# Slot attention scan: operands per head group, and another order of the work on GpSimd, VectorE and TensorE

## Chip, cores and metric

One Trainium2 chip, one core. The metric is the device time of one execution in microseconds (us): the median of the runs shown.

## What is computed

A model of four layers over x of shape (2, 512, 256) in float32: a gated slot attention ("A"), a transformer block with causal attention and a mixture of experts ("B"), a full attention with 16 small heads ("C"), and block B again ("D"). Each adds its result to x. The change is in A alone. Cut to what matters, for each of its 16 heads (key size 128, 128 slots):

```python
# q, k, v, w = silu(short_conv(layernorm(x) @ W)); w is l2-normalised; g = log decay per slot; beta per head
def step(carry, xs):
    Sk, Sv = carry
    q_t, k_t, v_t, w_t, g_t, b_t = xs
    gt = jnp.exp(g_t)
    bw = b_t[:, :, None] * w_t
    Sk = Sk * gt[:, :, None, :] + k_t[..., :, None] * bw[:, :, None, :]
    Sv = Sv * gt[..., None] + bw[..., None] * v_t[:, :, None, :]
    s = jnp.einsum('bhd,bhdm->bhm', q_t, Sk) * SCALE
    a = jax.nn.softmax(s, axis=-1)
    o_t = jnp.einsum('bhm,bhmd->bhd', a, Sv)
    return ((Sk, Sv), o_t)
```

followed by a gated RMS norm of o and a product with Wo.

## The kernel before

`slot_attention` works through the 16 heads in NG = 4 groups of HG = 4 heads (loop over g). Each engine has its own program and takes it in the order written; semaphores connect them. There is no planner: the order of work is written by hand.

A group has two parts. In the **projection** part TensorE projects x to 32 units (w, k, v, q for 2 batches and 4 heads). ScalarE scales each by the last tap of the short convolution (`taps`, L816), VectorE adds the other three taps (L1087), ScalarE applies silu. GpSimd squares w (L974), raises the sums to the power -0.5 (L978, operand `power`) and multiplies by `beta` (L980). The output of the group before is gated and added to x in the same part: GpSimd L965 and L967 make `rt_o`, which VectorE's L1064 reads.

The **scan** part takes the 512 tokens of each batch in chunks of 128. A "slot" s of the schedule is one chunk of one batch (SLOTS = 8, s % 2 is the batch, s // 2 the chunk). The recurrence inside a chunk is resolved in LEVELS = 7 levels (l = 0 to 6), each joining blocks of 2**l tokens. The schedule is a software pipeline: iteration s runs from -1 to 9, and works on four slots at once, `old` = s-2, `mid` = s-1, `now` = s, `new` = s+1, at each j = 0 to 6. The steps that matter here:

- TensorE: `products(new)` (L658) makes the products of keys and queries in a bank; `score(now, j)` (L682) the scores of a level; `state_score(now)` (L690) those against the carried state, only for now >= 2; `turn_keys(new, l)` (L631) transposes the decayed keys U; `own_score(new)` (L672) multiplies with the diagonal DG; `turn_slots(mid)` (L639) transposes the normalised slots; `pair(slot, l)` (L716).
- VectorE: `own_keys(new)` (L1115) writes DG, `mask_level(s, l)` (L1123) a masked copy of the products, `score(now, j)` multiplies a level's scores into `tmp` (L1135) and adds tmp to `acc` (L1138), `state_score(now)` (L1148, L1150) the same against the state, `normalise(mid)` (L1160, L1162) divides by the softmax sums, `pair` (L1186, L1192).
- GpSimd: `decay_keys(s, l)` (L1001) updates U and waits for the turn before it; `widen(s, l)` (L991) makes the decays of the next level; `decay_reach(now, j)` (L1013) updates S, and waits for VectorE's multiply of that level; `decay_slots(slot, l)` (L1020) waits for TensorE's pair.
- ScalarE copies what TensorE made: turned keys (L842), own scores (L858, `keep_own`), turned slots (L880).

The waits that the change touches:

```python
# TensorE own_score(s):   waits masked >= ... + 1          (own_keys done)
# TensorE score(s, 0):    waits masked >= ... + 2          (mask_level(s, 0) done)
# VectorE score(s, 0):    waits score_used of "own"        (keep_own done), then mask_level(s, 2)
# VectorE mask_level(s, 2): waits score_made of (s, 0)
# VectorE score(s, l>0):  waits chain_s of (s, l - 1)      (decay_reach(s, l - 1) done)
# VectorE state_score(s): waits chain_s of (s, 6)          (decay_reach(s, 6) done)
# TensorE turn_slots(s):  waits normed                     (normalise done)
```

The code of the change and what calls it, with the line numbers of the profile:

## Time and profile before

| | |
|---|---|
| median of 3 runs | 2825.06 us (2818.94 to 2825.99) |
| the profiled execution | 2818.94 us, span 2817.0 us |
| busy: TensorE, VectorE, ScalarE, GpSimd | 2402.7, 1744.1, 1204.1, 1022.4 us |
| slot attention, from the start to about | 1450 us |
| scans of its four groups | 141 to 362, 487 to 710, 828 to 1052, 1172 to 1395 us |
| mean granted TensorE clock | 0.935 |

The span is the time from the first to the last instruction of the execution that was profiled. A row of a timeline gives the start, the duration (both in us), the engine, the line of the kernel, the operation, what it writes and reads, how many instructions are merged in the row, and in brackets the idle time of the engine before it with what ended it. Engines are PE (TensorE), DVE (VectorE), ACT (ScalarE) and POOL (GpSimd). A granted clock of 1.00 is 2.4 GHz, 0.50 is 1.2 GHz.

### The profile page before, as it was taken

The page shows a single profiled execution, that of the slowest core. Times are in us where ns is not written, and L with a number is a line of the kernel's source. Part 1 is how long each engine was busy: PE and PEld are TensorE (multiplying, and loading weights), DVE is VectorE, ACT ScalarE, POOL GpSimd, SP SyncE. Part 2 cuts the span into 40 slices and gives each one's busy share as a digit, 9 for nine tenths or more (in the row PEclk, how much of TensorE's full clock was granted, in tenths as well). Part 3 has the DMA queues.
Part 4 walks back from the last instruction along what each step waited for, and adds up shares of the span by engine and source line. Part 5 has one row for each costly group of instructions (what it writes and reads, how often), then busy time and mean ns, then how long its engine had stood idle before and what let it go on. Part 6 is the DMA issues. An engine that isn't in the chain of part 4 may idle for free. (4 is left out here: it accounts for less than half of the span.)

```text
span 2817.0 us, 51029 instructions
## 1 busy us (share of the span) xinstructions
PE 2402.7 (85%) x18448; PEld 1654.4 (59%) x18448; DVE 1744.1 (62%) x3466; ACT 1204.1 (43%) x2945; POOL 1022.4 (36%) x1200
## 2 busy tenths in 40 slices
PE   6888788887888878889639999998889769999988
PEld 3377644776457754578526566676533346666675
DVE  3867676775867758677436667632457456766612
ACT  3645445553555534554314444422225334444401
POOL 0177511775227741277304434320120024444300
PEclk9999899998999979999779999998989989999989
DMA  2100001000010000000030000000100130000000
GB/s 51 40 3 2 2 16 34 2 2 2 15 34 2 3 2 15 16 2 2 2 101 18 17 17 17 6 0 1 46 1 1 24 89 18 17 12 10 6 0 15
DMA packets 74983, 46.64 MB, mean 17 GB/s; under 512 B 27416, under 2 KB 68256, under 8 KB 74400
## 3 DMA queue, kind: packets, MB, share of 16 engines
q1 hardware_dynamic: 74784, 43.95, 5.6%
q8 instruction: 129, 2.11, 0.3%
q14 instruction: 70, 0.57, 0.1%
HBM read 42.89 MB, written 1.05 MB: 16 GB/s over the span
## 5 line engine op out<-in xcount | busy, mean ns | idle before, releaser
L1087 DVE SCALAR_TENSOR_TENSOR work<-four,taps,work 128x511 f32<-128x511 f32 (+2 forms) x384 | 284.2, 747 | 119.4 <-ACT work L816 109.2
L1488 POOL TENSOR_TENSOR rot<-q_plain,ropes 128x512 f32<-128x512 f32 x66 | 83.6, 1267 | 707.1 <-ACT q_plain L1510 707.1
L560 PE MATMUL four<-xT,wring 128*128 128x512 f32 x512 | 258.9, 632 | 6.6 <-DMA wring<-in_Ww_dram 4.6
L842 ACT ACTIVATE work<-four 128x512 f32<-128x512 f32 x216 | 129.0, 597 | 272.0 <-PE four L631 245.9
L1459 DVE TENSOR_REDUCE nmaxf<-four 128x1 f32<-128x512 f32 (+3 forms) x256 | 125.7, 491 | 167.2 <-PE four L1385 160.3
L682 PE MATMUL four<-work 128*128 128x128 f32 x1536 | 214.5, 283 | 0.0
L1528 ACT ACTIVATE pr<-four,nmaxf 128x512 f32<-128x512 f32 (+3 forms) x256 | 133.9, 525 | 180.0 <-DVE nmaxf L1459 176.8
L1383 PE MATMUL four<-rot,rot 128*128 128x512 f32 (+3 forms) x512 | 192.4, 472 | 11.8 <-ACT oT L1323 6.1
L682 PEld LDWEIGHTS four<-work 128*128 128x128 f32 x1536 | 191.2, 194 | 3.9
L1013 POOL TENSOR_TENSOR work<-work 128x256 f32<-128x256 f32 x184 | 146.0, 793 | 76.4 <-DVE work L1135 57.5
L716 PE MATMUL bank<-work 128*32 128x16 f32 (+1 forms) x4864 | 99.5, 193 | 84.7 <-POOL work L1020 75.7
L1491 POOL TENSOR_TENSOR rpart<-q_plain,ropes 64x512 f32<-64x512 f32 x132 | 167.3, 1267 | 10.4
L1020 POOL TENSOR_TENSOR work<-work 128x256 f32<-128x256 f32 x184 | 145.1, 788 | 55.2 <-PE bank L716 45.4
L816 ACT ACTIVATE work<-four,taps 128x512 f32<-128x512 f32 x128 | 88.0, 687 | 178.4 <-PE four L560 178.1
L631 PE MATMUL four<-eye,work 128*128 128x128 f32 x864 | 134.0, 278 | 29.0 <-POOL work L1001 21.8
L1404 PE MATMUL bank<-pT,vv 128*128 128x512 f32 (+3 forms) x512 | 149.4, 435 | 5.2 <-ACT pT L1534 5.2
L560 PEld LDWEIGHTS four<-xT,wring 128*128 128x128 f32 x512 | 98.2, 204 | 94.5 <-issue 85.7
L716 PEld LDWEIGHTS bank<-work 128*32 128x32 f32 x4864 | 78.5, 117 | 120.7 <-POOL work L1020 94.4
L1383 PEld LDWEIGHTS four<-rot,rot 128*128 128x128 f32 x512 | 89.8, 196 | 99.9 <-issue 75.3
L1001 POOL TENSOR_TENSOR work<-work 128x256 f32<-128x256 f32 x184 | 126.2, 686 | 54.2 <-PE four L631 35.8
L1354 PE MATMUL four<-xT,wqkv 128*128 128x512 f32 x264 | 133.3, 629 | 9.3 <-DMA wqkv<-in_f_wv_dram 9.3
L1186 DVE TENSOR_TENSOR work<-work 128x256 f32<-128x256 f32 x160 | 83.9, 524 | 78.8 <-PE bank L716 75.9
(244 smaller groups left out, 5475.9 us busy)
## 6 DMA issues: line engine op xcount, KB each, us to landing
wqkv<-in_f_wq_dram SPq DMA_DIRECT2D x34, 128.0 KB, 2.2
wqkv<-in_f_wk_dram SPq DMA_DIRECT2D x34, 128.0 KB, 2.3
wqkv<-in_f_wv_dram SPq DMA_DIRECT2D x34, 128.0 KB, 2.3
wo<-in_f_wo_dram SPq DMA_DIRECT2D x2, 2048.0 KB, 10.8
we<-in_f_we_dram SPq DMA_DIRECT2D x4, 1024.0 KB
wring<-in_Ww_dram SPq DMA_DIRECT2D x4, 512.0 KB, 3.9
wring<-in_Wk_dram SPq DMA_DIRECT2D x4, 512.0 KB, 3.8
wring<-in_Wv_dram SPq DMA_DIRECT2D x4, 512.0 KB, 3.8
```

The costliest lines, as they stand in the source:

```text
L560: last = nc.tensor.matmul(k.bank[i % 3][:], wring[n % 2][:, c, h * P:(h + 1) * P], k.xT[:, c, b * T:(b + 1) * T], start=(c == 0), stop=(c ...
L631: last = nc.tensor.transpose(key_bank[:, h * P:(h + 1) * P], U[:, h], k.eye[:])
L682: last = nc.tensor.matmul(out[:, h], turned_keys(s, l)[:, h] if l else bw[:, b, c, h], masked_keys(l)[:, h].unsqueeze(1).broadcast_to([P, ...
L716: last = nc.tensor.matmul(out[rows, columns], lhsT, rhs, start=True, stop=True)
L1013: nc.gpsimd.tensor_tensor(halves(S[s % 3], l)[:, :, :, 1], halves(src, l)[:, :, :, 1], decay(s, l, 0), ALU.mult)\
L1020: nc.gpsimd.tensor_tensor(r, r, decay(s, l, 0), ALU.mult).then_inc(chain_p, 1)
L1087: ins = nc.vector.scalar_tensor_tensor(out=cbuf[i % 4][:, s:], in0=k.bank[i % 3][:, 0:T - s], scalar=taps[:, {"q": 0, "k": 1}.get(kind, 2) ...
L1354: last = nc.tensor.matmul(k.bank[(0, 7)[m]][:], wqkv[n][:, m, c, :], k.xT[:, c, b * T:(b + 1) * T], start=(c == 0), stop=(c == DC - 1))
L1383: nc.tensor.matmul(k.bank[2 + i % 2][:, 0:(qt + 1) * P], q[:, qt * P:(qt + 1) * P], kk[:, 0:(qt + 1) * P], start=True, stop=False)
L1404: last = nc.tensor.matmul(k.bank[6][:, t * P:], vv[u % 2][:, t, :], pT[u % 2][:, t, t * P:], start=(t == 0), stop=(t == CH - 1))
L1491: nc.gpsimd.tensor_tensor(part[0][half - lo:P - lo, :], flat[lo:lo + half, :], ropes[lo:lo + half, 1], ALU.mult).then_inc(halves_done[0], 1)
L1528: nc.scalar.activation(pr[n][:, 0:(qt + 1) * P], k.bank[2 + i % 2][:, 0:(qt + 1) * P], ACT.Exp, bias=nmax[:, n:n + 1], accum_out=rs[:, n:n ...
```

## The change

- `beta` and `taps` of one head group are copied by VectorE into `beta_g` and `taps_g` at the start of each group, and read from there; ScalarE waits for `taps_ready`.
- `power` gets the full shape of its readers in place of a broadcast.
- `tmp` no longer has words of its own: it lies in the first half of each head's part of DG. The work area is 128 words smaller.
- TensorE: `own_score(new)` at j = 6 stands behind `pair(mid, 3)`.
- GpSimd: at j = 5 and 6, `decay_keys(new, j - 4)` and `widen(new, j - 3)` stand ahead of `decay_reach(now, j)`.
- VectorE: `normalise(mid)` stands behind `score(now, 2)`. `own_keys(new)` moves from the end of j = 5 to j = 6, behind `state_score(now)`; `mask_level(new, 0)` moves from behind `score(now, 6)` to the end of j = 6.

```diff
+        beta_g, taps_g = sb("beta_g", [P, NT, HG]), sb("taps_g", [P, 3, HG, 4])
-        power = sb("power", [P, 1])
+        power = sb("power", [P, NT, HG])
-        tmp = part(256).rearrange(hv, h=HG)
+        tmp = DG[:, :, 0:64]
@@ TensorE, scan
-                            if j == LEVELS - 1 and new is not None:
-                                own_score(new)
                             if j >= LAG and mid is not None:
                                 pair(mid, j - LAG)
...
                             if j == 0 and mid is not None:
                                 turn_scores(mid)
+                            if j == LEVELS - 1 and new is not None:
+                                own_score(new)
@@ ScalarE, projection
-                    act.wait_ge(a_const, 8 * 16)
+                    act.wait_ge(taps_ready, g + 1)
...
-                                                 scale=taps[:, {"q": 0, "k": 1}.get(kind, 2), g * HG + h, 3:4]).then_inc(tapped, 1)
+                                                 scale=taps_g[:, {"q": 0, "k": 1}.get(kind, 2), h, 3:4]).then_inc(tapped, 1)
@@ GpSimd, projection (rt_w likewise)
-                        nc.gpsimd.tensor_tensor(rt_o[:], rt_o[:], power[:].unsqueeze(2).broadcast_to([P, NT, HG]), ALU.pow).then_inc(o_rstd, 1)
+                        nc.gpsimd.tensor_tensor(rt_o[:], rt_o[:], power[:], ALU.pow).then_inc(o_rstd, 1)
...
-                    nc.gpsimd.tensor_tensor(rt_w[:], rt_w[:], beta[:, :, g * HG:(g + 1) * HG], ALU.mult).then_inc(w_scale, 1)
+                    nc.gpsimd.tensor_tensor(rt_w[:], rt_w[:], beta_g[:], ALU.mult).then_inc(w_scale, 1)
@@ GpSimd, scan
+                            if j > 4 and new is not None:
+                                decay_keys(new, j - 4)
+                                widen(new, j - 3)
                             if now is not None and (now, j + LAG) in CHAIN_W:
                                 decay_keys(now, j + LAG)
                             if now is not None and j + LAG + 1 < LEVELS:
                                 widen(now, j + LAG + 1)
                             if now is not None and (now, j) in CHAIN_S:
                                 decay_reach(now, j)
-                            if j > 4 and new is not None:
-                                decay_keys(new, j - 4)
-                                widen(new, j - 3)
@@ VectorE, projection
+                    nc.vector.tensor_copy(beta_g[:], beta[:, :, bass.ds(g * HG, HG)])
+                    nc.vector.tensor_copy(taps_g[:], taps[:, :, bass.ds(g * HG, HG), :]).then_inc(taps_ready, 1)
...
-                                                                 scalar=taps[:, {"q": 0, "k": 1}.get(kind, 2), g * HG + h, j:j + 1],
+                                                                 scalar=taps_g[:, {"q": 0, "k": 1}.get(kind, 2), h, j:j + 1],
@@ VectorE, scan
                             if j == 3 and mid is not None:
                                 first_values(mid)
+                            if now is not None:
+                                score(now, j)
+                            if j == LEVELS - 1 and now is not None and now >= B:
+                                state_score(now)
+                            if j == LEVELS - 1 and new is not None:
+                                own_keys(new)
                             if j == 2 and mid is not None:
                                 normalise(mid)
-                            if now is not None:
-                                score(now, j)
-                            if j == LEVELS - 1 and new is not None:
-                                mask_level(new, 0)
-                            if j == LEVELS - 1 and now is not None and now >= B:
-                                state_score(now)
...
-                            if j == 5 and new is not None:
-                                own_keys(new)
                             if j == LEVELS - 1 and new is not None:
+                                mask_level(new, 0)
                                 mask_level(new, 1)
...
-WORK_WORDS = 12672
+WORK_WORDS = 12544
```

## Rows read from the trace of the kernel before

**Rows 1.** The page: busy time of the engines.
```profile
PE 2402.7 (85%) x18448; PEld 1654.4 (59%) x18448; DVE 1744.1 (62%) x3466; ACT 1204.1 (43%) x2945; POOL 1022.4 (36%) x1200
```

**Rows 2.** Busy time by stretch: window, PE, PEld, DVE, ACT, POOL, clock, DMA share, GB/s.
```profile
141.00:362.00 221.00, 183.74 (x2830) 160.21 (x2830) 146.39 (x337) 101.81 (x314) 149.22 (x218) 0.93 0.01 2
...
253.00:278.00 25.00, 22.29 (x366) 20.11 (x365) 19.37 (x46) 12.71 (x40) 19.57 (x30) 1.00 0.01 2
```

**Rows 3.** Timeline of VectorE, end of iteration 4, and iteration 5.
```profile
251.14 0.68 DVE L1115 TENSOR_TENSOR work<-bank,eye 128x512 f32<-128x512 f32 x1
...
252.65 0.42 DVE L1123 TENSOR_TENSOR work<-bank,masks 128x256 f32<-128x256 f32 x1
253.19 0.69 DVE L1148 TENSOR_TENSOR work<-four,work 128x512 f32<-128x512 f32 x1
253.92 0.69 DVE L1150 TENSOR_TENSOR work<-work 128x512 f32<-128x512 f32 x1
...
260.29 0.88 DVE L1162 TENSOR_TENSOR work<-work,sums 128x512 f32<-128x512 f32 x1
...
277.84 0.69 DVE L1148 TENSOR_TENSOR work<-four,work 128x512 f32<-128x512 f32 x1
```

**Rows 4.** Timeline of TensorE in the same stretch.
```profile
252.31 0.60 PE L631 MATMUL four<-eye,work 128*128 128x128 f32 x4
252.75 1.06 PE L672 MATMUL four<-work,bw 128*128 128x128 f32 x8
...
254.11 1.16 PE L682 MATMUL four<-work,bw 128*128 128x128 f32 x8
255.10 0.60 PE L631 MATMUL four<-eye,work 128*128 128x128 f32 x4
...
261.70 0.68 PE L716 MATMUL bank<-work 128*64 128x64 f32 x8 [1.25 <-POOL work L1020]
262.31 0.66 PE L639 MATMUL four<-eye,work 128*128 128x128 f32 x4
```

**Rows 5.** Timeline of GpSimd in the same stretch, and one widening of iteration 1.
```profile
252.30 0.79 POOL L1013 TENSOR_TENSOR work<-work 128x256 f32<-128x256 f32 x1 [0.68 <-DVE work L1135]
253.17 0.67 POOL L1001 TENSOR_TENSOR work<-work 128x256 f32<-128x256 f32 x1
253.91 0.79 POOL L991 TENSOR_TENSOR work<-work 128x32 f32<-128x32 f32 x1
...
255.85 0.65 POOL L1001 TENSOR_TENSOR work<-work 128x256 f32<-128x256 f32 x1 [0.28 <-PE four L631]
...
259.70 0.92 POOL L1013 TENSOR_TENSOR work<-work 128x256 f32<-128x256 f32 x1
260.69 0.95 POOL L1020 TENSOR_TENSOR work<-work 128x256 f32<-128x256 f32 x1
...
181.31 0.24 POOL L991 TENSOR_TENSOR work<-work 128x32 f32<-128x32 f32 x1
```

**Rows 6.** Timeline of VectorE, level 2 of iterations 1 and 3.
```profile
166.41 0.18 DVE L1160 RECIPROCAL sums<-sums 128x4 f32<-128x4 f32 x1 [2.20 <-ACT work L874]
...
212.16 0.90 DVE L1162 TENSOR_TENSOR work<-work,sums 128x512 f32<-128x512 f32 x1
```

**Rows 7.** Timeline of TensorE in iterations 0, 1 and 3.
```profile
158.21 0.66 PE L631 MATMUL four<-eye,work 128*128 128x128 f32 x4 [1.05 <-POOL work L1001]
...
167.37 1.09 PE L639 MATMUL four<-eye,work 128*128 128x128 f32 x4 [3.02 <-DVE work L1162]
168.26 1.91 PE L682 MATMUL four<-work 128*128 128x128 f32 x8
...
213.18 0.66 PE L639 MATMUL four<-eye,work 128*128 128x128 f32 x4
```

**Rows 8.** Timeline of VectorE at the start of group 1.
```profile
358.25 2.32 DVE L1087 SCALAR_TENSOR_TENSOR work<-four,taps,work 128x511 f32<-128x511 f32 x3 [11.60 <-ACT work L816]
```

**Rows 9.** Timeline of GpSimd at the start of group 1.
```profile
355.36 5.42 POOL L967 TENSOR_TENSOR rt_o<-rt_o,power 128x32 f32<-128x32 f32 x1
```

More of the change, by code:

```diff
@@ L368, in slot_attention @@
         rest_in, f_in = sem("rest_in"), sem("f_in")
+        taps_ready = sem("taps_ready")
         projected, tapped, conved, silued = sem("projected"), sem("tapped"), sem("conved"), sem("silued")
@@ L977, in _ @@
                     pool.wait_ge(w_power, g * 2 + 1)
-                    nc.gpsimd.tensor_tensor(rt_w[:], ss_w[:], power[:].unsqueeze(2).broadcast_to([P, NT, HG]), ALU.pow).then_inc(w_power, 1)
+                    nc.gpsimd.tensor_tensor(rt_w[:], ss_w[:], power[:], ALU.pow).then_inc(w_power, 1)
                     pool.wait_ge(w_power, g * 2 + 2)
-                    nc.gpsimd.tensor_tensor(rt_w[:], rt_w[:], beta[:, :, g * HG:(g + 1) * HG], ALU.mult).then_inc(w_scale, 1)
+                    nc.gpsimd.tensor_tensor(rt_w[:], rt_w[:], beta_g[:], ALU.mult).then_inc(w_scale, 1)
                     pool.wait_ge(gated, g * 8 + 8)
```

## Prediction

> **What bounds the kernel now.** I read the page first. TensorE is busy 85% of the span [rows 1], but that is an average over four stages, and the diff touches only the first, the slot attention. So I read next the busy times by stretch. The slot attention runs four groups of heads. Each has a projection part of some 120 us and a scan of some 221 us (the first scan is the stretch 141 to 362 us). Within a scan the work repeats once per slot, and one such iteration is the stretch 253 to 278 us: TensorE 22.3 of 25 us, VectorE 19.4, GpSimd 19.6, granted clock 1.00 (2.4 GHz) [rows 2]. No engine is full. Three are near it, so an iteration is set by hand-overs between them in the order each queue is written in. The period is the distance between two state scores on VectorE, 253.19 and 277.84: 24.65 us [rows 3].
>
> To see what sets it I read the timeline engine by engine over the end of iteration 4 and the start of iteration 5 (now=4, new=5). TensorE goes without a wait from the turn of the new keys (L631, 252.31) through own_score (L672), a pair (L716) and score (L682, 254.11) to the next turn (L631, 255.10) [rows 4]. GpSimd's decay_keys (L1001, 255.85) has waited 0.28 us for that turn; from there GpSimd is busy without a gap until its L1020 at 260.69, for which TensorE's L716 waits 1.25 us at 261.70 [rows 4, 5]. After it TensorE leads again. So the ring is TensorE, GpSimd, TensorE; any delay of TensorE's turn at 255.10 is paid by every iteration. VectorE stands beside this ring. Nothing in it waits for a transfer.
>
> **The change, part by part.**
>
> *Level 6, the state score.* Before, GpSimd does decay_reach(now, 6) first (L1013, 252.30), which waits only for VectorE's level 6 multiply. VectorE uses that time for mask_level(new, 0) (L1123, 252.65) and starts the state score at 253.19, 0.10 us after decay_reach ends [rows 3, 5]. After the change GpSimd, which takes its work in order, must first do decay_keys(new, 2) and widen(new, 3). The former waits for TensorE's turn (L631, 252.31 to 252.91). With the 0.15 us hand-over seen at 255.70 to 255.85, it runs 253.06 to 253.73 (0.67 us). The widening takes 0.24 us where VectorE leaves it alone and 0.79 beside the state score [rows 5]; it now runs while VectorE waits, so I take 0.3. Then decay_reach: 0.79 us, with 0.08 us between instructions. It ends near 254.95, and the state score starts at 255.05, 1.85 us late. Behind the waiting state score on VectorE stand own_keys, the pair, both masks and the whole of the next level 0.
>
> *own_keys behind the state score.* The two operations of the state score take 0.73 us each, start to start [rows 3]. own_keys (0.68 us) now starts at 256.5 and ends near 257.2, where before it was done at 251.82. TensorE's own_score waits for it: the pair moved ahead of it fills TensorE until 253.2, and then TensorE stands still for 4.0 us, until 257.25. own_score and score(5, 0) take 0.98 and 0.99 us start to start [rows 4], so the turn L631 comes at 259.2 instead of 255.10: **+4.1 us**. mask_level(new, 0) is done near 258.0, before score(5, 0) can start at 258.2, so the late mask costs nothing in itself. What the diff gains here is small: VectorE's level 6 multiply starts 0.1 us earlier without own_keys ahead of it, and decay_keys(new, 1) runs earlier at level 5, but its result goes to a turn that stands in TensorE's queue behind the level 6 score and the state score. The delay is least, 3.9 us, with the widening at 0.24 and the 0.1 us kept; with a widening of 0.79 it is 4.6 us. It falls in iterations 2 to 6, which have a state score and a new slot: 5 per group, 20.5 us. Iterations 0 and 1 have a new slot but no state score: own_keys moves only behind the two operations of level 6 (0.45 us each, start to start in this stretch), worth 0.5 to 1.1 us; I take 0.8 each, 1.6 us per group. Iteration 7 has no new slot and -1 no level 6: nothing.
>
> *normalise behind score(now, 2).* Before, normalise's multiply (L1162, 0.88 us) ends at 261.17 and TensorE's turn of the slots (L639) comes at 262.31, held by the pair at 261.70: 1.1 us to spare [rows 3, 4]. After, VectorE first does a mask and the level 2 multiply and add. The multiply waits for decay_reach(5, 1), which ends at 260.62 [rows 5], so it runs from 260.7; the add ends near 261.6, the reciprocal near 261.8, normalise at 262.7, and the turn comes at 262.8: +0.5 us. The gain on the other side, an earlier decay_reach(5, 2), is hidden, since GpSimd is busy with other entries of its queue. In iteration 3 the turn comes 0.1 us after normalise's end (212.16 + 0.90, then 213.18) [rows 6, 7], and the same working gives about +1.2 us; in iteration 1 normalise waits for the exponentials on ScalarE [rows 6], and loses nothing. Six iterations: 5 x 0.5 + 1.2 = 3.7 us per group, 1.5 at the least (only part late) and 6 at the most.
>
> *Operands.* Two copies per group on VectorE (128x32 and 128x48 words) stand where VectorE has waited 11.6 us for ScalarE [rows 8]; at well under 1 us they lie under TensorE's first projection. Were that cover gone they would cost at most 1 us a group, and ScalarE's new wait on them as much. The power operand without a broadcast does not change the number of elements of an operation of 5.42 us, which ends at 360.78 [rows 9] while its reader in VectorE's queue stands behind later convolutions: nothing, even if it ran a microsecond more or less. tmp inside DG is read and written by the same VectorE queue in strided pieces, as the level operations already do: nothing.
>
> *The clock.* The iterations now run at 1.00. The first iteration of each scan has the nearest row to a 4 us stall: TensorE waits 3.02 us, and then four transposes take 1.09 us in place of 0.66 and eight matmuls 1.91 in place of 1.06 [rows 4, 7], the 1.2 GHz level; the three groups of operations after that wait lose 1.7 us. Behind a 4 us stall stand own_score, score and the turn, which at that level would lose about 0.85 + 0.85 + 0.4 = 2.1 us, all on the path. The lower level may come in part while TensorE still waits, or not each time, so I take 1.2 us for each of the 20 stalls: **24 us**, with the ends 0 and 42. The Trainium skill (TensorE: Matmul & The Clock Gate, "HAM oscillation — how this bites in real kernels") describes a loop whose every round contains one long pause and which therefore starts each round at the low clock; by that rule the term is the full 42 us, which is the first rival below.
>
> **The sum.** Per group 20.5 + 1.6 + 3.7 = 25.8 us, for four groups 103 us. With 24 us of clock: 127 us. The profiled execution took 2818.9 us (span 2817.0), the lowest of the three runs and 6.1 below their median of 2825.1. So 2946 for such an execution, and 2952 against the median.
>
> **Rivals.**
> (a) *The clock falls at every stall:* 103 + 42 gives 2970. For it is that all four scans hold a 3 us wait like that of the first scan [rows 7]; against it, that the stretch around it runs near full.
> (b) *Half of it is hidden:* the new keys are turned early enough that decay_reach(now, 6) isn't displaced, and only the own_keys move counts. The state score stays at 253.19, own_keys ends at 255.3, TensorE's turn comes 2.3 us late: 4 x (11.5 + 1.6) + 8 for normalise + 5 of clock gives 2890 to the next ten. Against it: the turn is issued behind the level 6 state score matmuls in TensorE's queue [rows 4], so it can't be early.
> (c) *Faster:* new keys first in GpSimd's queue relieves TensorE. In iteration 0, without a state score, TensorE waits 1.05 us for decay_keys(new, 1) [rows 7], and that wait goes; if as much were gained in all 28 iterations with a new slot and own_score had slack of 4 us or more, the time would be 2825 - 29 = 2796. It decides only from where own_score isn't next in TensorE's queue; here score(new, 0) and the turn stand right behind it.
> (d) *No change:* the ring isn't as read, VectorE's and TensorE's 4 us are taken up by the waits in levels 1 to 5: 2825. Against it: the largest of them, the 1.25 us at 261.70, is for a GpSimd operation that follows the same turn, so it moves with it [rows 4].
>
> **Chances.** Forecast (2930 to 2962) 0.60, (a) and somewhat above 0.22, (b) 0.10, (c) 0.03, (d) 0.03, larger than all 0.02. The range 2895 to 2990 leaves out (c), (d), most of (b) and the largest. A measurement of this kernel can tell about 0.3% (8.5 us) from no change: faster 0.03, same 0.03, slower 0.94.
>
> **What would show it.** In the changed kernel's timeline: the period between state scores near 30 us; GpSimd's L1001 and L991 of the new slot ahead of L1013 at level 6; the state score's idle ended by that L1013; a TensorE stall of about 4 us before own_score, ended by VectorE's own_keys; a granted clock under 1.00 in the iterations; iteration 7 and the projection parts unchanged; the stages after 1450 us the same length. The prediction is wrong if the stall is there and the period doesn't grow by 4 us (the ring isn't the one I read), or if the clock term lies outside 0 to 42 us.

## The result and the profile after

The changed kernel takes 2941.07 us (median of four runs, 2938.27 to 2942.12) against 2825.52 us before: a ratio of 1.0412, 95% interval 1.0394 to 1.0431, or 115.5 us more. The forecast was 2952, range 2895 to 2990. The execution that was profiled took 2951.58 us (span 2949.6), about 10 us more than the others; its mean granted clock is 0.917, theirs 0.921 to 0.924. So the trace holds 132.6 us more than the trace before, where the timed runs hold 115.5.

Nearly all of it lies in the scans. From the start of own_score of slot 0 to that of slot 7 the first scan takes 190.1 us, before 157.8; the other three lose 31 to 32 us as well, together 128 us. The busy times by stretch (columns as in [rows 2]) of the first two scans and of everything behind the slot attention; the last line is that same part of the kernel before:

```profile
141.00:395.00 254.00, 194.30 (x2834) 170.08 (x2833) 143.78 (x342) 104.60 (x318) 145.33 (x217) 0.89 0.01 2
518.00:771.00 253.00, 194.93 (x2830) 171.15 (x2828) 142.98 (x340) 102.44 (x314) 144.31 (x217) 0.88 0.01 2
1577.00:2949.60 1372.60, 1231.61 (x5584) 775.57 (x5584) 758.00 (x1462) 509.28 (x1191) 366.67 (x292) 0.93 0.07 20
...
1450.00:2817.00 1367.00, 1230.30 (x5584) 775.04 (x5584) 757.93 (x1462) 508.96 (x1191) 366.36 (x292) 0.94 0.07 19
```

A scan takes some 254 us where it took 221 [rows 2], with the same work on TensorE (2834 and 2830 recorded instructions; a few records can be missing from a trace). VectorE and GpSimd are busy for less time than before, not more; TensorE is busy for 10 us more, and the granted clock has fallen from 0.93 to 0.89. The first reading is therefore: more waiting, and matmuls that take longer.

The timeline of VectorE at the end of iteration 4 and the next state score. L1139 is the multiply of level 6, L1152 and L1154 the state score, L1119 own_keys, L1127 the masks (before L1135, L1148, L1150, L1115 and L1123):

```profile
267.35 0.42 DVE L1139 TENSOR_TENSOR work<-four,work 128x256 f32<-128x256 f32 x1 [0.39 <-PE four L684]
...
270.61 0.69 DVE L1152 TENSOR_TENSOR work<-four,work 128x512 f32<-128x512 f32 x1 [2.38 <-POOL work L1015]
271.34 0.69 DVE L1154 TENSOR_TENSOR work<-work 128x512 f32<-128x512 f32 x1
272.06 0.69 DVE L1119 TENSOR_TENSOR work<-bank,eye 128x512 f32<-128x512 f32 x1
...
276.54 0.42 DVE L1127 TENSOR_TENSOR work<-bank,masks 128x256 f32<-128x256 f32 x1 [2.66 <-PE four L684]
276.88 0.41 DVE L1139 TENSOR_TENSOR work<-four,gT 128x256 f32<-128x256 f32 x1
...
301.08 0.69 DVE L1152 TENSOR_TENSOR work<-four,work 128x512 f32<-128x512 f32 x1 [2.37 <-POOL work L1015]
```

The period is 30.47 us (270.61 to 301.08) against 24.65 [rows 3]. VectorE, which went from one operation to the next at this place, now waits 2.38 us for GpSimd's decay_reach, and then 2.66 us more for TensorE. GpSimd (L1003 decay_keys, L993 widen, L1015 decay_reach; compare [rows 5]):

```profile
268.79 0.67 POOL L1003 TENSOR_TENSOR work<-work 128x256 f32<-128x256 f32 x1 [1.44 <-PE four L633]
269.54 0.24 POOL L993 TENSOR_TENSOR work<-work 128x32 f32<-128x32 f32 x1
269.86 0.62 POOL L1015 TENSOR_TENSOR work<-work 128x256 f32<-128x256 f32 x1
...
277.01 0.65 POOL L1003 TENSOR_TENSOR work<-work 128x256 f32<-128x256 f32 x1 [5.81 <-PE four L633]
```

The order is the new one: decay_keys and the widening first, behind TensorE's turn, and decay_reach last. TensorE in the same stretch (L633 the turns of the keys, L718 the pairs, L674 own_score, L684 score, L641 the turns of scores and slots; compare [rows 4]):

```profile
268.04 0.60 PE L633 MATMUL four<-eye,work 128*128 128x128 f32 x4
268.57 0.45 PE L718 MATMUL bank<-work 128*32 128x16 f32 x32
272.81 2.08 PE L674 MATMUL four<-work,bw 128*128 128x128 f32 x8 [3.79 <-DVE work L1119]
274.68 1.75 PE L684 MATMUL four<-work,bw 128*128 128x128 f32 x8
276.27 0.60 PE L633 MATMUL four<-eye,work 128*128 128x128 f32 x4
...
282.54 0.68 PE L718 MATMUL bank<-work 128*64 128x64 f32 x8 [0.93 <-POOL work L1022]
283.86 0.66 PE L641 MATMUL four<-eye,work 128*128 128x128 f32 x4 [0.64 <-DVE work L1166]
```

Here are the three largest terms of the forecast. TensorE stands still for 3.79 us before own_score, and own_keys (L1119) ends that wait. own_score takes 2.08 us instead of 1.06 and score 1.75 instead of 1.16: the 1.2 GHz level. And the turn of the slots now waits 0.64 us for normalise (L1166), which it did not before. From turn to turn (L633) pass 8.23 us in place of 2.79 [rows 4].

Iteration 4 of the first scan is a mild case of the low clock. In the second scan the same place reads:

```profile
618.36 2.08 PE L674 MATMUL four<-work,bw 128*128 128x128 f32 x8 [3.79 <-DVE work L1119]
620.23 1.92 PE L684 MATMUL four<-work,bw 128*128 128x128 f32 x8
621.94 1.06 PE L633 MATMUL four<-eye,work 128*128 128x128 f32 x4
```

Here score and the turn behind it run at the 1.2 GHz level too. The 20 periods from state score to state score are 26.35 to 31.09 us.

The fourth term, iterations 0 and 1, shows as two shorter waits for own_keys (own_score of slots 1 and 2), where before own_score of slot 1 started without a wait, behind a turn that had waited 1.05 us [rows 7]:

```profile
159.00 1.16 PE L674 MATMUL four<-work,bw 128*128 128x128 f32 x8 [2.02 <-DVE work L1119]
...
184.15 1.16 PE L674 MATMUL four<-work,bw 128*128 128x128 f32 x8 [0.56 <-DVE work L1119]
```

### The profile page after: what moved, and what is told of

Same layout as the page of the kernel before. It is cut to its first block and busy times, and to the rows that moved or that the text cites. A ratio compares the mean times of both kernels' runs of the same rounds, so it can differ in the third digit from the quotient of the medians.

```text
span 2949.6 us, 51037 instructions
## 1 busy us (share of the span) xinstructions
PE 2448.9 (83%) x18448; PEld 1697.7 (58%) x18448; DVE 1726.3 (59%) x3474; ACT 1204.9 (41%) x2945; POOL 1008.3 (34%) x1200
## 3 DMA queue, kind: packets, MB, share of 16 engines
HBM read 42.89 MB, written 1.05 MB: 15 GB/s over the span
## 5 line engine op out<-in xcount | busy, mean ns | idle before, releaser
L1091 DVE SCALAR_TENSOR_TENSOR work<-four,taps_g,work 128x511 f32<-128x511 f32 (+2 forms) x384 | 284.1, 747 | 87.4 <-ACT work L818 77.3
L1003 POOL TENSOR_TENSOR work<-work 128x256 f32<-128x256 f32 x184 | 129.3, 703 | 255.0 <-PE four L633 231.0
L684 PE MATMUL four<-work 128*128 128x128 f32 x1536 | 215.4, 284 | 0.0
L684 PEld LDWEIGHTS four<-work 128*128 128x128 f32 x1536 | 192.4, 195 | 3.9
L718 PE MATMUL bank<-work 128*32 128x16 f32 (+1 forms) x4864 | 102.4, 197 | 75.1 <-POOL work L1022 65.8
L633 PE MATMUL four<-eye,work 128*128 128x128 f32 x864 | 141.6, 290 | 24.1 <-POOL work L1003 17.0
L818 ACT ACTIVATE work<-four,taps_g 128x512 f32<-128x512 f32 x128 | 88.1, 688 | 175.8 <-PE four L562 175.6
L1015 POOL TENSOR_TENSOR work<-work 128x256 f32<-128x256 f32 x184 | 142.5, 774 | 30.9 <-DVE work L1139 18.0
L1022 POOL TENSOR_TENSOR work<-work 128x256 f32<-128x256 f32 x184 | 131.1, 713 | 49.9 <-PE bank L718 38.3
L718 PEld LDWEIGHTS bank<-work 128*32 128x32 f32 x4864 | 81.2, 122 | 114.2 <-POOL work L1022 83.0
L1139 DVE TENSOR_TENSOR work<-four,work 128x256 f32<-128x256 f32 x192 | 81.1, 422 | 111.1 <-PE four L684 75.2
```

What stands on the lines that cost most here:

```text
L633: last = nc.tensor.transpose(key_bank[:, h * P:(h + 1) * P], U[:, h], k.eye[:])
L684: last = nc.tensor.matmul(out[:, h], turned_keys(s, l)[:, h] if l else bw[:, b, c, h], masked_keys(l)[:, h].unsqueeze(1).broadcast_to([P, ...
L718: last = nc.tensor.matmul(out[rows, columns], lhsT, rhs, start=True, stop=True)
L1015: nc.gpsimd.tensor_tensor(halves(S[s % 3], l)[:, :, :, 1], halves(src, l)[:, :, :, 1], decay(s, l, 0), ALU.mult)\
L1022: nc.gpsimd.tensor_tensor(r, r, decay(s, l, 0), ALU.mult).then_inc(chain_p, 1)
L1091: ins = nc.vector.scalar_tensor_tensor(out=cbuf[i % 4][:, s:], in0=k.bank[i % 3][:, 0:T - s], scalar=taps_g[:, {"q": 0, "k": 1}.get(kind, ...
```

## The experiments

Eleven runs were made on three chips, ten of them of other kernels and one of the changed kernel again; each is compared with the kernel before on the same chip. Its medians there were 2821.2 us (the first four runs below), 2823.7 (GpSimd's order put back, the first filler, own_keys ahead, decay_slots first) and 2822.8 (the other three). The changed kernel itself was first measured beside a median of 2825.5. The table gives the medians; each run is told below it.

| run | median us | ratio to before (95%) | against before |
|---|---|---|---|
| GpSimd's order alone | 2850.1 | 1.0097 (1.0074 to 1.0120) | +29 |
| own_keys moved alone | 2887.6 | 1.0236 (1.0212 to 1.0259) | +66 |
| normalise moved alone | 2845.5 | 1.0070 (1.0048 to 1.0092) | +24 |
| all moves, operands as before | 2944.9 | 1.0441 (1.0419 to 1.0463) | +124 |
| changed, GpSimd's order put back | 2895.9 | 1.0261 (1.0240 to 1.0281) | +72 |
| changed, filler ahead of every own_score | 2931.2 | 1.0381 (1.0362 to 1.0401) | +108 |
| changed, filler at the stalls alone | 2918.1 | 1.0336 (1.0310 to 1.0362) | +95 |
| changed, again | 2948.8 | 1.0448 (1.0431 to 1.0466) | +126 |
| own_keys ahead of the state score | 2842.2 | 1.0061 (1.0041 to 1.0080) | +18 |
| decay_slots first | 2818.0 | 0.9983 (0.9971 to 0.9995) | -6 |
| decay_slots and pair first | 2809.5 | 0.9957 (0.9942 to 0.9972) | -13 |

**GpSimd's order alone.** The kernel before with one edit:

```diff
+                            if j > 4 and new is not None:
+                                decay_keys(new, j - 4)
+                                widen(new, j - 3)
                             if now is not None and (now, j + LAG) in CHAIN_W:
                                 decay_keys(now, j + LAG)
...
                                 decay_reach(now, j)
-                            if j > 4 and new is not None:
-                                decay_keys(new, j - 4)
-                                widen(new, j - 3)
```

> The kernel before, with GpSimd's order alone changed: decay_keys(new) and widen(new) ahead of decay_reach(now, j) at j = 5 and 6. My reading (a ring of hand-overs in which every delay of TensorE's turn counts): decay_reach(now, 6) ends 1.85 us later, the state score's first multiply too, and TensorE's score(new, 0) waits for the bank that it frees, so the turn comes about 1.8 us late in the 20 iterations with a state score and a new slot: +34 to +38 us, 2860 to 2864, state score period near 26.5 us, no low clock, since TensorE stands still for less than 2 us. Rival: the delay of GpSimd is hidden and own_keys alone costs: 2826 within 5.

Measured +29 us, less than the 34 to 38 expected. The timelines of VectorE (the state score), then TensorE (score) of this run:

```profile
257.48 0.69 DVE L1148 TENSOR_TENSOR work<-four,work 128x512 f32<-128x512 f32 x1 [1.77 <-POOL work L1013]
...
258.31 1.13 PE L682 MATMUL four<-work,bw 128*128 128x128 f32 x8 [1.50 <-DVE work L1148]
```

The displaced decay_reach holds the state score, and TensorE waits 1.50 us for the bank that its first multiply frees. The second and third periods of each scan are 26.2 us (24.64 to 24.84 before), 1.4 to 1.6 us more, a little less than the 1.8 expected, and there is no low clock at these stalls. The rival, a hidden delay at 2826, falls.

**own_keys moved alone.** The kernel before with the edits of VectorE and TensorE for own_keys, the mask and own_score, GpSimd and normalise as before:

```diff
@@ TensorE
-                            if j == LEVELS - 1 and new is not None:
-                                own_score(new)
                             if j >= LAG and mid is not None:
                                 pair(mid, j - LAG)
...
+                            if j == LEVELS - 1 and new is not None:
+                                own_score(new)
@@ VectorE
-                            if j == LEVELS - 1 and new is not None:
-                                mask_level(new, 0)
                             if j == LEVELS - 1 and now is not None and now >= B:
                                 state_score(now)
+                            if j == LEVELS - 1 and new is not None:
+                                own_keys(new)
...
-                            if j == 5 and new is not None:
-                                own_keys(new)
                             if j == LEVELS - 1 and new is not None:
+                                mask_level(new, 0)
                                 mask_level(new, 1)
```

> The kernel before, with the move of own_keys, mask_level(new, 0) and own_score alone; GpSimd, normalise and the operands as before. My reading: the state score stays where it was and own_keys ends 1.5 to 2.1 us after its start, so TensorE's turn comes 2.3 us late in 20 iterations and 0.5 to 1.1 in 8 more: +52 us, 2878; a stall of a little over 2 us may bring the low clock at some of them, up to +15 more, 2893. Rival: own_keys costs only when the state score is late as well: below 2845.

Measured +66 us, at the upper end. Two timelines of TensorE from the first scan of this run show why the figure has a spread. The stall is the same in both:

```profile
233.99 1.93 PE L672 MATMUL four<-work,bw 128*128 128x128 f32 x8 [2.08 <-DVE work L1115]
235.71 1.91 PE L682 MATMUL four<-work,bw 128*128 128x128 f32 x8
...
262.42 1.16 PE L672 MATMUL four<-work,bw 128*128 128x128 f32 x8 [2.08 <-DVE work L1115]
263.41 1.06 PE L682 MATMUL four<-work,bw 128*128 128x128 f32 x8
```

Behind one stall of 2.08 us the low clock comes, behind the next it does not; in the whole run it comes behind 12 of the 20. Where it does not, the period is 26.81 us, 2.2 more than before, which is the 2.3 of the working; where it does, it is 28.4.

**normalise moved alone.**

```diff
-                            if j == 2 and mid is not None:
-                                normalise(mid)
                             if now is not None:
                                 score(now, j)
+                            if j == 2 and mid is not None:
+                                normalise(mid)
```

> The kernel before, with normalise(mid) behind score(now, 2) alone. My reading: the turn of the slots comes 0.5 us late in five iterations of a group and 1.2 in one, 3.7 us a group, +15 us: 2840 (between 2832 and 2849). Rival: it is hidden, because TensorE waits for GpSimd's pair there anyway: 2826 within 4. Second rival: the earlier decay_reach(now, 2) gains: below 2820.

Measured +24 us, more than the 15 forecast though just within the bounds, and for another reason than the working gave. Where nothing else happens, a period is only 0.2 to 0.4 us above before (25.03 to 25.05 against 24.64 to 24.84), and that of iteration 3 in the first scan has not changed (24.28 against 24.35), where +1.2 was forecast. But in 8 of the 24 iterations 2 to 7 TensorE waits longer for normalise. The turn of the slots (L639) in a usual iteration and in one of the eight, with the pair ahead of it (L716) and score behind it (L682):

```profile
262.54 0.66 PE L639 MATMUL four<-eye,work 128*128 128x128 f32 x4 [0.64 <-DVE work L1162]
...
581.72 0.68 PE L716 MATMUL bank<-work 128*64 128x64 f32 x8 [1.23 <-POOL work L1020]
584.05 1.12 PE L639 MATMUL four<-eye,work 128*128 128x128 f32 x4 [1.66 <-DVE work L1162]
584.96 1.91 PE L682 MATMUL four<-work 128*128 128x128 f32 x8
```

Two waits of 1.23 and 1.66 us stand close together, and the low clock comes behind them; it does so in seven of the eight, and such a period is up to 28.93 us long. The eighth shows the wait without the clock: 24.33 us where the kernel before has 22.63, so 1.7 us. By that, the periods of this trace, 28.5 us longer in all, hold some 17 us of waits and some 12 of clock (an estimate: eight times 1.7 us and 3 us in the other twelve periods, the rest clock). VectorE and GpSimd in the same two iterations show where the longer wait comes from (L1186 the multiply of pair, ahead of normalise, L1162 normalise's own last, L1013 decay_reach):

```profile
259.45 0.43 DVE L1186 TENSOR_TENSOR work<-work 128x256 f32<-128x256 f32 x1
259.55 0.92 POOL L1013 TENSOR_TENSOR work<-work 128x256 f32<-128x256 f32 x1
...
261.71 0.78 DVE L1162 TENSOR_TENSOR work<-work,sums 128x512 f32<-128x512 f32 x1
...
579.99 0.92 POOL L1013 TENSOR_TENSOR work<-work 128x256 f32<-128x256 f32 x1 [0.54 <-POOL work L991]
580.35 0.84 DVE L1186 TENSOR_TENSOR work<-work 128x256 f32<-128x256 f32 x1
...
582.89 1.11 DVE L1162 TENSOR_TENSOR work<-work,sums 128x512 f32<-128x512 f32 x1
```

The same operations take 0.84 for 0.43 us and 1.11 for 0.78. Both have only operands in SBUF (the on-chip memory of the tiles), and so have GpSimd's beside them. In the usual iteration the multiply starts 0.10 us ahead of decay_reach and keeps its 0.43 us; in the other it starts 0.36 us behind it and takes 0.84. That this overlap is the cause was read from the trace, not tried by a run.

**All moves, operands as before.** The changed kernel with `beta`, `taps` and `power` read as before:

```diff
-                    act.wait_ge(taps_ready, g + 1)
+                    act.wait_ge(a_const, 8 * 16)
...
-                    nc.vector.tensor_copy(beta_g[:], beta[:, :, bass.ds(g * HG, HG)])
-                    nc.vector.tensor_copy(taps_g[:], taps[:, :, bass.ds(g * HG, HG), :]).then_inc(taps_ready, 1)
```

> The changed kernel with beta, taps and power read as before (no copies per group, no wait for them, the power operand broadcast); all moves and tmp inside DG stay. My reading: the operands are worth nothing, so 2941 within 4. Rival: the copies or the new wait lie on the path at the start of each group, 1 to 2 us each: 2933 to 2937.

2944.9 us, against 2941.1 and 2948.8 for the two series of the changed kernel on other chips: no difference that can be told. On the same chip the three moves one by one give 29 + 66 + 24 = 119 us, and 124 together. That the two are so close is in part chance: the 1.66 us waits of the run with normalise alone do not occur in the changed kernel (its waits for normalise are 0.63 to 0.64 us in all of iterations 2 to 7), and GpSimd's order is worth more in it than alone, as the next run shows. tmp inside DG was not tried by itself.

**The changed kernel with GpSimd's order put back.**

```diff
-                            if j > 4 and new is not None:
-                                decay_keys(new, j - 4)
-                                widen(new, j - 3)
...
                                 decay_reach(now, j)
+                            if j > 4 and new is not None:
+                                decay_keys(new, j - 4)
+                                widen(new, j - 3)
```

> The changed kernel with GpSimd's order alone put back (decay_reach(now, j) ahead of the new slot's decay_keys). The 1.85 us of the displaced state score go, and the stall falls from 3.8 to about 2.1 us: -34 us without the clock, 2907; the low clock comes at fewer of the 20 stalls, up to 15 us more: 2892 to 2907. Rival: own_keys behind the state score holds the chain by itself and GpSimd's order is hidden beneath it: within 5 of 2941.

+72 us against before on this chip, as expected, and some 43 less than the 115.5 of the changed kernel on another. GpSimd's order is worth more here than alone (29). The trace shows a large part of why: the stalls are 2.08 us again and the low clock follows 8 of the 20, where it follows all 20 stalls of 3.79 us in the changed kernel.

**Filler in the stalls.** The changed kernel, with matmuls added whose results own_score overwrites; nothing of the computation is left out:

```diff
 def own_score(s):
                         b, c = place(s)
-                        pe.wait_ge(masked, (g * SLOTS + s) * 8 + 1)
                         out = score_free(s, "own")
+                        for n in range(3):
+                            for h in range(HG):
+                                nc.tensor.matmul(out[:, h], bw[:, b, c, h], chunk(qT, s)[:, h], start=True, stop=True)
+                        pe.wait_ge(masked, (g * SLOTS + s) * 8 + 1)
```

> The changed kernel, with three extra rounds of own_score's matmuls (other columns, results overwritten) issued on TensorE ahead of its wait for own_keys, so that it works through 3.2 us of the 3.8 us stall. They add work and take nothing from the chain. If the part of the slowdown above 4 us an iteration is the low clock after the stall: the granted clock stays at 1.00 there, the state score periods shrink from about 30.3 to 28.9 and the time falls by 20 to 32 us, to 2909 to 2921. Rival: the long durations behind the stall have another cause, or the extra work delays the chain: 2941 or more.

2931.2 us: ten less than the 2941 of the other chip, not twenty to thirty. The clock did as expected: none of the 20 stalls is followed by the low level, and the periods are 28.89 us. But the filler also stands ahead of own_score of slots 0 to 2, where the wait is shorter than the filler (2.02 and 0.56 us ahead of slots 1 and 2) or absent, and there it lengthens the scan: from own_keys of slot 0 to the first state score 70.3 us, 66 to 68 in the changed kernel. So it was tried with `for n in range(3 * (s > B))`, together with the changed kernel on the same chip:

> As the run with filler matmuls, but with them only ahead of own_score of slots 3 to 7, where the 3.8 us stalls are; before, they also stood ahead of slots 0 to 2, where there is little or no stall and they lengthened each scan by some 3.5 us. Expected if the low clock after the stalls is a term of its own: no low clock at the 20 stalls, scans of about 212 us (221 in the changed kernel), and 20 to 25 us less than the changed kernel on the same chip, near 2917. Rival: the extra matmuls at the stalls themselves cost time, and it stays within 10 us of the changed kernel.

> The changed kernel once more, on the chip of the filler run, as its base: 2941 within 6, a low clock after all 20 stalls.

2918.1 against 2948.8 us: with three rounds of matmuls more in 20 iterations, the kernel is 31 us faster, more than the 20 to 25 expected. The changed kernel itself missed its expectation by 2 us (2941 within 6); the low clock does follow all 20 of its stalls again. The scan lengths in the expectation, 212 and 221 us, are not those of the stretches above: from own_keys of slot 0 to the last state score a scan takes 214 to 216 us in the changed kernel and 206 to 208 in this run, so it is some 8 us shorter, near the 9 meant. The periods of this run, added up over the 20, are 36 us less than in the profiled execution of the changed kernel.

TensorE in iteration 4, own_score now L677, the filler L674:

```profile
265.37 0.60 PE L633 MATMUL four<-eye,work 128*128 128x128 f32 x4
...
266.27 2.94 PE L674 MATMUL four<-qT,bw 128*128 128x128 f32 x24
270.14 1.16 PE L677 MATMUL four<-work,bw 128*128 128x128 f32 x8 [0.92 <-DVE work L1122]
271.13 1.06 PE L687 MATMUL four<-work,bw 128*128 128x128 f32 x8
272.03 0.60 PE L633 MATMUL four<-eye,work 128*128 128x128 f32 x4
```

own_score and score take 1.16 and 1.06 us again. From turn to turn are 6.66 us: 3.9 more than before's 2.79, with no low clock in it. That is the price of the displaced state score and of own_keys behind it, without the clock.

**own_keys ahead of the state score.** tmp may lie in DG as long as own_keys comes after the level 6 multiply and its add; the state score does not use tmp. The kernel before with:

```diff
-        tmp = part(256).rearrange(hv, h=HG)
+        tmp = DG[:, :, 0:64]
...
                             if j == LEVELS - 1 and new is not None:
+                                own_keys(new)
                                 mask_level(new, 0)
...
-                            if j == 5 and new is not None:
-                                own_keys(new)
```

> The kernel before, with tmp inside DG and own_keys and mask_level(new, 0) at j = 6 directly behind score(now, 6), ahead of the state score; all else as before. It keeps what the change gains in memory and fills the wait for decay_reach(now, 6) with own_keys. My reading: the state score starts 0.2 to 0.5 us later and TensorE's own_score, which is issued before the pair, 0.65 us later: +10 to +16 us, 2831 to 2838. Rival: any move of own_keys behind level 6 costs as much as the one of the change, since own_score is next in TensorE's queue: 2870 or more.

+18 us, just above the 10 to 16 forecast. It shows where most of the 66 us came from: leaving level 5 for the place behind level 6 costs some 18, going behind the state score the rest.

**decay_slots first.** If GpSimd's queue is a part of the ring, then its order there can gain too. The kernel before with:

```diff
+                            if j < LAG and old is not None and (old, j + 4) in CHAIN_S:
+                                decay_slots(old, j + 4)
                             if now is not None and (now, j) in CHAIN_S:
                                 decay_reach(now, j)
...
-                            if j < LAG and old is not None and (old, j + 4) in CHAIN_S:
-                                decay_slots(old, j + 4)
```

> The kernel before, with decay_slots(old, j + 4) ahead of decay_reach(now, j) in GpSimd's queue at j = 0 to 2. If GpSimd's queue is the part of the ring between the turn and TensorE's pair(old, 6), as I read it, decay_slots(old, 5) ends 1.0 us earlier, the pair and the turn of the slots with it, and decay_reach(now, 1) still comes in time: 0.9 us less in 24 iterations, -22 us, about 2801. Rival: decay_reach moved back makes VectorE late, and the time stays within 5 of before or grows.

-6 us, not -22. In iteration 5 (decay_slots, L1020, on GpSimd; pair, L1186, on VectorE; pair(old, 6), L716, and the turn of the slots, L639, on TensorE):

```profile
257.78 0.62 POOL L1020 TENSOR_TENSOR work<-work 128x256 f32<-128x256 f32 x1
...
258.72 0.84 DVE L1186 TENSOR_TENSOR work<-work 128x256 f32<-128x256 f32 x1
...
259.66 0.65 PE L716 MATMUL bank<-work 128*64 128x64 f32 x8 [1.35 <-issue]
260.64 0.66 PE L639 MATMUL four<-eye,work 128*128 128x128 f32 x4 [0.33 <-DVE work L1162]
```

decay_slots did come early: it ends at 258.40. But TensorE's pair(old, 6) waited 1.35 us all the same, until 0.10 us behind the end of VectorE's pair(old, 5), and the turn of the slots 0.33 us for normalise. So it is in 12 of the 24 iterations 2 to 7; in the other 12 the pair waits 0.55 to 0.71 us. VectorE, which I had set beside the ring, took over at once. Hence the next edit, in addition:

```diff
+                            if j == 1 and old is not None:
+                                pair(old, 5)
                             if now is not None:
                                 score(now, j)
...
-                            if j < LAG and old is not None:
+                            if j in (0, 2) and old is not None:
                                 pair(old, j + 4)
```

> The kernel before, with decay_slots(old, j + 4) ahead of decay_reach(now, j) on GpSimd, and on VectorE pair(old, 5) ahead of score(now, 1). With GpSimd's part alone the trace showed TensorE's pair(old, 6) waiting for VectorE's pair(old, 5), and the turn of the slots for normalise, which stands behind it. If so, VectorE's pair comes 1.3 us earlier, normalise 0.4 us, and 24 iterations give 10 us more: 2805 to 2812. Rival: the level 1 score moved back holds decay_reach and so the level 2 score: within 4 of the version with GpSimd's part alone, 2818, or slower.

```profile
258.48 0.68 PE L716 MATMUL bank<-work 128*64 128x64 f32 x8 [0.46 <-POOL work L1020]
259.09 0.66 PE L639 MATMUL four<-eye,work 128*128 128x128 f32 x4
```

2809.5 us, 0.9957 of before: the wait at pair(old, 6) is 0.46 us instead of 1.25 [rows 4], and this version beats the kernel before by 0.4%, and so both kernels.

## Why the prediction was right, and which of its steps were not

**What bounds the kernel.** The ring of TensorE's turn, GpSimd and TensorE's pair held: a delay of 3.9 us put into it came out as 3.9 us of period (28.90 against 24.65 with the clock at 1.00, of which 0.4 is normalise). VectorE was nearer to the ring than the prediction had it, as the two last runs showed.

**The state score behind GpSimd.** Forecast: 1.85 us late. The state score (L1152) waits 2.38 us, ended by decay_reach. It starts 2.57 us behind the turn's start (268.04 to 270.61), before 0.88 (252.31 to 253.19): 1.7 us late. The difference is in decay_reach, which takes 0.62 us while VectorE stands still, not 0.79.

**own_keys behind it, and the stall.** Forecast: a stall of 4.0 us, the turn 4.1 us late, bounds 3.9 to 4.6. Measured: a stall of 3.79 us, and 3.9 us without the clock (6.66 less 2.79), at the lower bound. For 20 iterations 78 us, forecast 82. The two parts add as the prediction said: 1.4 to 1.6 us for the displaced decay_reach alone, 2.2 for own_keys alone.

**Iterations 0 and 1.** Forecast 0.8 us each, 6.4 us in all. From own_score of slot 0 to that of slot 2 pass 39.4 us in two scans of the changed kernel, 40.5 and 41.3 in the two where the low clock follows the wait of 2.02 us; before it was 36.2 to 36.6. So these two iterations cost about 3 us a scan without the clock, 12 us in all, nearly twice the forecast, and 15 with it. With own_keys moved alone the distance is 38.0 us in two of the scans, 1.6 above before, as forecast. The rest comes with GpSimd's order, which displaces decay_reach(now, 5) as well, and VectorE's level 6 multiply, now ahead of own_keys, waits for that. In iteration 0 it waits 0.99 us, with own_keys moved alone 0.61:

```profile
157.33 0.42 DVE L1139 TENSOR_TENSOR work<-four,work 128x256 f32<-128x256 f32 x1 [0.99 <-POOL work L1015]
```

The prediction had decay_keys(new, 1) run earlier at level 5, but gave what it displaces there no price.

**normalise.** Forecast: +0.5 us in five iterations and +1.2 in one. The distance from the turn of the keys to that of the slots is 7.59 us (276.27 to 283.86), before 7.21 (255.10 to 262.31): +0.4. The 1.2 us of iteration 3 did not come: with filler at the stalls, which keeps the low clock out of it, the same distance there is 7.59 us (214.98 to 222.57), before 7.08 (206.10 to 213.18), so +0.5. At 0.4 us in 24 iterations the term is about 10 us, forecast 15 (an estimate from these rows). The run with normalise alone came to 24 us by what the working did not have: a longer wait in eight iterations, where VectorE's operations are slower, and the low clock behind seven of them. The changed kernel shows neither at this place.

**Operands.** Forecast nothing, and nothing was measured beyond the 8 us by which two series of the changed kernel differ.

**The clock.** Forecast 24 us, ends 0 and 42. This term was too small for what was measured of it: the runs with and without filler put it at 31 us, and the periods of the profiled execution at 36. The first timed series leaves less: 115.5 less the 95 us of order below is some 20 us (an estimate, as the 95 are from another chip). The prediction halved the price because the low level might come in part while TensorE still waits, or not each time; in fact it followed every one of the 20 stalls, as rival (a) said. The price per stall, read as the period less the one with filler, is 1.1 to 2.2 us: 2.0 us or more in eleven of the 20 (31.09 against 28.90 at the most), and less where the level rose during score, as in iteration 4 of the first scan (own_score and score lose 1.02 and 0.59 us). Rival (a) had 2.1 us for each. The Trainium skill (TensorE: Matmul & The Clock Gate, "HAM oscillation — how this bites in real kernels") says that a loop with one long pause in each round pays for the low clock in every round; the trace agrees, with 20 of 20 stalls of 3.8 us.

**The sum.** 103 us of order and 24 of clock. Measured with filler at the stalls: 95 us of order (2918.1 less 2822.8, with the low clock behind the 2.1 us wait of iteration 0 still in it), and 31 of clock on that chip. The two errors have opposite signs, and so have those within the order: 78 for 82 and about 10 for 15 on one side, 12 for 6.4 on the other. Part of the closeness of 2952 to 2941 is owed to that, which is luck. Besides, the changed kernel measures 2941.1 on one chip and 2948.8 on another, where the kernel before measures 2825.5 and 2822.8, so some 8 to 10 us are not the forecast's.

**The rivals.** (b), half of it hidden, falls with GpSimd's order alone (+29) and with the trace, which shows decay_reach displaced. (c) and (d) fall with the result. The 1.05 us wait of iteration 0 that (c) named did go, but own_score behind it then waits 2.02 us. A gain from the order of GpSimd's queue is there all the same: another order gave 6 us, and 13 with VectorE's pair moved too.

## What to carry to other kernels

In a pipeline written out by hand, a moved operation costs what now stands ahead of it, as far as another engine waits for its result, and not its own duration. Here own_keys, an operation of 0.7 us, cost 2.2 us an iteration, because it was put behind the state score and TensorE had nothing else to do. Find the ring first and compare the start of one operation in it with its next start; then a move is worth its delay times its rounds, if it lies in the ring, and near nothing if not. Where several queues are nearly full, add the price of the low TensorE clock to each stall, and expect a gain on one engine to end at the next one that is nearly full: here 1.0 us won on GpSimd became about 0.25 us an iteration (6 us in 24), until VectorE's queue was changed as well.

## What the runs showed of the hardware

- A stall need not be long to bring the 1.2 GHz level. All 20 stalls of 3.8 us did; of those of 2.08 us 12 of 20 did with own_keys moved alone and 8 of 20 with GpSimd's order put back, some and not others in the same scan; of 20 single waits of 1.50 us none did (GpSimd's order alone); and two waits of 1.23 and 1.66 us with 0.7 us of matmuls between them did in seven of the eight iterations that had them (normalise moved alone).
- What the low level costs differs from stall to stall: 1.1 to 2.2 us of period behind the 3.8 us stalls. Behind the pair of waits the longest period is 28.93 us against 25.04; some 1.3 us of that are the longer wait itself (24.33 against 23.01 where the clock stayed), which leaves up to 2.6 us for the clock (an estimate from these periods).
- Extra matmuls in a stall, with results nobody reads, made the kernel 31 us faster. Three rounds of them (2.8 to 2.9 us) ahead of each of slots 0 to 2, where the wait is short or absent, lengthened the way from own_keys of slot 0 to the first state score from 66 to 68 us to 70.3.
- The same GpSimd operation takes 0.62 us while VectorE waits and 0.79 while it works (decay_reach), and a small one 0.24 against 0.79 (the widening); VectorE's multiply of 128x256 takes 0.43 us when it starts ahead of GpSimd's operation and 0.84 when it starts behind it (259.45 and 580.35 above). The Trainium skill (SBUF — State Buffer, "Who interferes with whom") says that a VectorE instruction with two SBUF inputs contends with a GpSimd one that reads SBUF; the trace agrees, with these pairs. When an order changes what runs beside what, such durations move with it.
